# A mixture-of-experts router: top two by maximum and first place, with exact bf16 one-hot products

## What was changed

The top two are found by two rounds of maximum, equality and first place (the first of equal values wins, by the largest of `NE - r`); `pick` holds the one-hot of each choice, and `chosen` is their sum, in bf16. The counts' `ones` and triangle (`before_b`, copied by GpSimd) are bf16. The one-hot tiles are bf16; the choice number is split in two columns (120 times the block, and the token), and the gate into three bf16 parts, which are multiplied behind the numbers by a second run of sixteen products and added up in `slot_gate`. The gates and the list of experts are worked out at other places of VectorE's order. Several small tiles move in the arena.

```diff
-        cmp_a = cut(10624, 512).rearrange("p (t e j) -> p t e j", t=NT, e=NE)
-        cmp_b = cut(11136, 512).rearrange("p (t e j) -> p t e j", t=NT, e=NE)
...
-        row_hot = cut(2560, TOPK * NT * P).rearrange("p (i r) -> p i r", i=TOPK * NT)
-        tile_hot = cut(4608, TOPK * NT * 2 * NSLOT).rearrange("p (i w s) -> p i w s", i=TOPK * NT, w=2)
+        row_hot = cut(3072, TOPK * NT * P // 2).bitcast(BF16).rearrange("p (i r) -> p i r", i=TOPK * NT)
+        tile_hot = cut(4608, TOPK * NT * 5 * NSLOT // 2).bitcast(BF16).rearrange("p (i w s) -> p i w s", i=TOPK * NT, w=5)
+        tile_is = cut(5376, TOPK * NT * NSLOT // 2).bitcast(BF16).rearrange("p (i s) -> p i s", i=TOPK * NT)
+        gate_parts = cut(5632, 24).bitcast(BF16).rearrange("p (w i) -> p w i", w=3)[0:TT]
+        before_b = cut(10880, TT // 2).bitcast(BF16)[0:TT]
...
-        ones = sb("ones", [TT, TT])
+        ones = sb("ones", [TT, TT], BF16)
...
+            pe.wait_ge(before_set, 1)
             pe.wait_ge(route_step, CHOSEN)
...
-            mm = pe.matmul(pos, before, chosen, start=False, stop=True, skip_group_check=True)
+            mm = pe.matmul(pos, before_b, chosen, start=False, stop=True, skip_group_check=True)
             mm.then_inc(count_done, 1)
 
-            keep_warm(pe, 15)
-
-
-            for i in range(TOPK * NT):
-                if i % NT == 0:
-                    pe.wait_ge(hot_set, i // NT + 1)
-                mm = pe.matmul(ps[:, 6, 0:2 * NSLOT], row_hot[0:TT, i, :],
-                               tile_hot[0:TT, i, :, :].rearrange("p w s -> p (w s)"),
-                               start=(i == 0), stop=(i == TOPK * NT - 1))
-            mm.then_inc(turned_to_slots, 1)
-            keep_warm(pe, 18)
+            keep_warm(pe, 14)
+
+
+            def to_slots(columns, out):
+                for i in range(TOPK * NT):
+                    if i % NT == 0:
+                        pe.wait_ge(hot_set, i // NT + 1)
+                    mm = pe.matmul(out, row_hot[0:TT, i, :],
+                                   tile_hot[0:TT, i, columns, :].rearrange("p w s -> p (w s)"),
+                                   start=(i == 0), stop=(i == TOPK * NT - 1))
+                return mm
+
+            to_slots(slice(0, 2), ps[:, 6, 0:2 * NSLOT]).then_inc(turned_to_slots, 1)
+            keep_warm(pe, 8)
+            pe.wait_ge(gate_hot_set, 1)
+            to_slots(slice(2, 5), ps[:, 5, 0:3 * NSLOT]).then_inc(gates_turned, 1)
+            keep_warm(pe, 10)
...
-            cube = [TT, NT, NE, NE]
-            step(dve.tensor_tensor(cmp_a[0:TT], over(prob, 2, cube), over(prob, 3, cube), ALU.is_equal))
-            step(dve.tensor_tensor(cmp_a[0:TT], cmp_a[0:TT], over(lower, 1, cube), ALU.mult))
-            step(dve.tensor_tensor(cmp_b[0:TT], over(prob, 2, cube), over(prob, 3, cube), ALU.is_gt))
-            step(dve.tensor_tensor(cmp_a[0:TT], cmp_a[0:TT], cmp_b[0:TT], ALU.add))
-            step(dve.tensor_reduce(rank, cmp_a[0:TT], AX.X, ALU.add))
             step(dve.memset(chosen[:, NT, :], 0.0))
-            step(dve.tensor_scalar(chosen[:, 0:NT, :], rank, float(TOPK), None, ALU.is_lt))
+            flat = [TT, NT, NE]
+            for n in range(TOPK):
+                rest = left if n else prob
+                step(dve.tensor_reduce(top, rest, AX.X, ALU.max))
+                step(dve.tensor_tensor(order, rest, over(top, 2, flat), ALU.is_equal))
+                step(dve.tensor_tensor(order, order, over(first_no, 1, flat), ALU.mult))
+                step(dve.tensor_reduce(first, order, AX.X, ALU.max))
+                step(dve.tensor_tensor(pick[:, n, :, :], order, over(first, 2, flat), ALU.is_equal))
+                if n == 0:
+                    step(dve.scalar_tensor_tensor(left, pick[:, 0, :, :], -2.0, prob, ALU.mult, ALU.add))
+            dve.tensor_tensor(chosen[:, 0:NT, :], pick[:, 0, :, :], pick[:, 1, :, :], ALU.add).then_inc(route_step, 1)
+            steps += 1
             assert steps == CHOSEN
-            for n in range(TOPK):
-                step(dve.tensor_scalar(pick[:, n, :, :], rank, float(n), None, ALU.is_equal))
+            step(dve.tensor_tensor(picked[:, 1], pick, over(prob, 1, [TT, TOPK, NT, NE]), ALU.mult))
+            step(dve.tensor_reduce(gates, picked[:, 1], AX.X, ALU.add))
             dve.wait_ge(count_done, 1)
...
-            step(dve.tensor_tensor(picked[:, 1], pick, over(prob, 1, [TT, TOPK, NT, NE]), ALU.mult))
-            step(dve.tensor_reduce(gates, picked[:, 1], AX.X, ALU.add))
             hot = [TT, TOPK * NT, NSLOT]
-            step(dve.tensor_tensor(tile_hot[0:TT, :, 0, :], over(slot_tile, 2, hot), over(tile_no, 1, hot), ALU.is_equal))
-            step(dve.tensor_tensor(tile_hot[0:TT, :, 1, :], tile_hot[0:TT, :, 0, :], over(gates, 2, hot), ALU.mult))
-            step(dve.tensor_tensor(tile_hot[0:TT, :, 0, :], tile_hot[0:TT, :, 0, :], over(choice_no, 2, hot), ALU.mult))
+            step(dve.tensor_tensor(tile_is[0:TT], over(slot_tile, 2, hot), over(tile_no, 1, hot), ALU.is_equal))
+            step(dve.tensor_tensor(tile_hot[0:TT, :, 0, :], tile_is[0:TT], over(choice_no, 2, hot), ALU.mult))
+            step(dve.tensor_scalar(tile_hot[0:TT, :, 1, :], tile_is[0:TT], token_no, None, ALU.mult))
             dve.wait_ge(places_set, 1)
...
+            step(dve.tensor_copy(gate_parts[:, 0, :], gates))
+            step(dve.tensor_tensor(gate_left, gates, gate_parts[:, 0, :], ALU.subtract))
+            step(dve.tensor_copy(gate_parts[:, 1, :], gate_left))
+            step(dve.tensor_tensor(gate_parts[:, 2, :], gate_left, gate_parts[:, 1, :], ALU.subtract))
+
+            dve.wait_ge(turned_to_slots, 1)
+            number, work, empty = slot_work[:, 0, :], row_work[:, 0, :], row_work[:, 1, :]
+            step(dve.tensor_scalar(number, ps[:, 6, 0:NSLOT], float(TT), None, ALU.mult))
+            step(dve.tensor_tensor(number, ps[:, 6, NSLOT:2 * NSLOT], number, ALU.add))
+            step(dve.tensor_scalar(work, number, T + 0.5, -float(T), ALU.is_gt, ALU.mult))
+            step(dve.scalar_tensor_tensor(work, number, -1.0, work, ALU.add, ALU.add))
+            dve.tensor_scalar(row_in[:, :], work, 0.0, None, ALU.max).then_inc(rows_in_set, 1)
             step(dve.tensor_tensor(ended, over(ends, 1, [TT, NHALF, NE]), over(half_no, 2, [TT, NHALF, NE]), ALU.is_le))
             step(dve.tensor_reduce(expert_f, ended, AX.X, ALU.add))
             dve.tensor_scalar(expert_of[:, :], expert_f[0:1, :], NE - 1.0, None, ALU.min).then_inc(experts_set, 1)
-
-            dve.wait_ge(turned_to_slots, 1)
-            number = ps[:, 6, 0:NSLOT]
-            work = slot_work[:, 0, :]
-            step(dve.tensor_scalar(work, number, T + 0.5, -float(T), ALU.is_gt, ALU.mult))
-            step(dve.scalar_tensor_tensor(work, number, -1.0, work, ALU.add, ALU.add))
-            dve.tensor_scalar(row_in[:, :], work, 0.0, None, ALU.max).then_inc(rows_in_set, 1)
-            empty = slot_work[:, 1, :]
+            for w in range(3):
+                i = dve.tensor_tensor(tile_hot[0:TT, :, 2 + w, :], tile_is[0:TT], over(gate_parts[:, w, :], 2, hot), ALU.mult)
+            i.then_inc(gate_hot_set, 1)
             step(dve.tensor_scalar(empty, number, 0.0, None, ALU.is_equal))
             step(dve.tensor_tensor(empty, empty, dump_row, ALU.mult))
-            dve.tensor_copy(slot_gate[:, :], ps[:, 6, NSLOT:2 * NSLOT])
             dve.scalar_tensor_tensor(row_out[:, :], number, -1.0, empty, ALU.add, ALU.add).then_inc(rows_out_set, 1)
...
             for part in range(2):
                 stage_up(0, part, e, first=True)
+            dve.wait_ge(gates_turned, 1)
             dve.memset(hid_T[HALF:P, :, 5, :], 0.0)
+            dve.tensor_copy(slot_gate[:, :], ps[:, 5, 0:NSLOT]).then_inc(gates_set, 1)
+            for n in range(1, 3):
+                dve.wait_ge(gates_set, n)
+                dve.tensor_tensor(slot_gate[:, :], slot_gate[:, :], ps[:, 5, n * NSLOT:(n + 1) * NSLOT],
+                                  ALU.add).then_inc(gates_set, 1)
+            dve.wait_ge(gates_set, 3)
...
+            pool.wait_ge(route_const_in, 32)
+            pool.tensor_copy(before_b, before).then_inc(before_set, 1)
             pool.wait_ge(rows_stored, 16 * NC)
```

More of the change, by code:

```diff
@@ L45 @@
 TT = 120
-LOGITS_LESS, CHOSEN = 2, 12
+LOGITS_LESS, CHOSEN = 2, 18
 LEVEL_STEPS = 8
@@ L123, in build @@
         norm = small(72, 16).rearrange("p (n t) -> p n t", n=2)
-        rank = small(88, 64).rearrange("p (t e) -> p t e", t=NT)
-        chosen = small(152, 72).rearrange("p (t e) -> p t e", e=NE)
+        order = small(88, 64).rearrange("p (t e) -> p t e", t=NT)
+        chosen = small(152, 36).bitcast(BF16).rearrange("p (t e) -> p t e", e=NE)
+        first = small(188, 8)
         pick = small(224, 128).rearrange("p (n t e) -> p n t e", n=TOPK, t=NT)
@@ L138, in build @@
         gates = small(1152, 16)
-        slot_work = cut(6528 + 1168, 2 * NSLOT).rearrange("p (n s) -> p n s", n=2)
```

(30 more changed lines are left out.)

## What the kernel has to compute

```python
scores = jax.nn.softmax(xt @ router_w, axis=-1)
expert_weights, expert_idx = jax.lax.top_k(scores, TOP_K)
h = jax.nn.gelu(jnp.einsum('td,edf->tef', xt, w1), approximate=False) * jnp.einsum('td,edf->tef', xt, v1)
y = jnp.einsum('tef,efd->ted', h, w2)
yk = jnp.take_along_axis(y, expert_idx[:, :, None], axis=1)
out = jnp.sum(expert_weights[:, :, None] * yk, axis=1) + bias
```

## Where the time went without the edit

| what | value |
| --- | --- |
| time, median of 3 | 629.9 us (628.65 to 631.5) |
| the profiled execution, its own time | 629.37 us |
| its span | 627.6 us |
| TensorE busy | 577.8 us (92%) |
| VectorE busy | 323.4 us (52%) |
| chain that ended last | PE 77%, DVE 9%, issue 7%, ACT 3%, DMA 2% |
| granted TensorE clock, 262 to 278 us | 0.70 |
| the same, 278 to 292 us | 0.85 |
| the same, 292 to 305 us | 0.87 |

### Profiler output for the unedited kernel

How to read it: one execution, slowest core, us unless ns; L and a number is a source line. 1 busy time by engine, 2 the same in 40 slices (tenths; PEclk the granted TensorE clock), 3 DMA queues, 4 the chain that set the end, 5 groups by cost and what they waited for, 6 DMA issues and landing times.

```text
span 627.6 us, 13726 instructions
## 1 busy us (share of the span) xinstructions
PE 577.8 (92%) x5498; PEld 373.4 (59%) x5499; DVE 323.4 (52%) x520; ACT 229.3 (37%) x360; POOL 100.3 (16%) x79
## 2 busy tenths in 40 slices
PE   9998999999999998978999999999998985489887
PEld 6755665656566565676455555555566754476674
DVE  1345454434645444454444334443435689963696
ACT  0243343343334333410244433443321262465435
POOL 0011121111112111002112221222130004422102
PEclk9999999999999999959999999999998997599899
DMA  8104143150414310021111000010018000000001
GB/s 340 49 1 177 36 159 113 79 192 17 177 33 159 112 80 17 15 64 46 64 35 33 33 25 25 33 34 29 18 44 245 1 2 1 2 1 2 0 1 63
DMA packets 11468, 40.12 MB, mean 64 GB/s; under 512 B 2090, under 2 KB 5858, under 8 KB 10162
## 3 DMA queue, kind: packets, MB, share of 16 engines
q1 hardware_dynamic: 9617, 34.76, 15.7%
q0 software_dynamic: 1824, 4.98, 2.4%
HBM read 35.28 MB, written 4.46 MB: 63 GB/s over the span
## 4 chain that ended last, share of the span: by engine, by line
PE 77%; DVE 9%; issue 7%; ACT 3%; DMA 2%; POOL 1%; DVEq 0%; SPq 0%; POOLq 0%; ACTq 0%
PE ps L624 15%; PE ps L456 9%; PE ps L526 9%; PE ps L659 8%; PE ps L279 6%; PE ps L481 4%; PE ps L470 3%; PE ps L643 2%; PE ps L506 2%; PE ps L730 2%; PE ps L431 2%; PE ps L493 2%; DVE arena L1145 2%; PE ps L263 2%; PE ps L271 2%
## 5 line engine op out<-in xcount | busy, mean ns | idle before, releaser
L624 PE MATMUL ps<-experts,arena 128*64 x304 | 98.7, 469 | 1.2 <-ACT arena L953 1.2
L628 PE MATMUL ps<-arena 128*64 128x352 f32 x288 | 93.6, 469 | 0.0
L456 PE MATMUL ps<-hn,arena 128*128 128x480 f32 x192 | 83.9, 579 | 3.6 <-ACT arena L876 1.0
L279 PE MATMUL ps<-mean_w 128*128 128x128 f32 x454 | 63.7, 305 | 5.9 <-ACT experts L1076 2.9
L624 PEld LDWEIGHTS ps<-experts,arena 128*64 128x64 f32 x304 | 40.5, 138 | 43.9 <-issue 39.5
L279 PEld LDWEIGHTS ps<-mean_w 128*128 128x128 f32 x454 | 60.9, 217 | 8.4 <-issue 4.2
L1124 DVE TENSOR_TENSOR arena<-ps,arena 128x480 f32<-128x480 f32 x32 | 19.6, 652 | 88.0 <-PE ps L470 88.0
L456 PEld LDWEIGHTS ps<-hn,arena 128*128 128x128 f32 x192 | 34.5, 190 | 42.5 <-issue 32.8
L1555 POOL TENSOR_TENSOR arena<-arena,stat 128x960 f32<-128x960 f32 x16 | 28.8, 1798 | 186.5 <-DVE stat L1137 186.5
L526 PE MATMUL ps<-arena 128*128 128x480 f32 x128 | 55.7, 578 | 1.5 <-DMA arena<-w_out_dram 1.5
L659 PE MATMUL ps<-experts,arena 128*64 x228 | 53.2, 383 | 0.7 <-DVE arena L1277 0.7
(11 more groups left out here) (210 smaller groups left out, 912.7 us busy)
## 6 DMA issues: line engine op xcount, KB each, us to landing
experts<-experts_dram SPq DMA_DIRECT2D x8, 2176.0 KB, 8.8
arena<-w_qkv_dram SPq DMA_DIRECT2D x8, 512.0 KB, 3.6
arena<-w_out_dram SPq DMA_DIRECT2D x8, 256.0 KB, 2.6
arena<-ys SPq DMA_DIRECT2D x4, 480.0 KB, 6.9
experts<-w_up_dram SPq DMA_DIRECT2D x1, 1024.0 KB, 10.8
experts<-w_down_dram SPq DMA_DIRECT2D x1, 1024.0 KB, 14.1
arena<-x_patches_dram SPq DMA_DIRECT2D x2, 480.0 KB, 4.7
arena<-x_patches_dram SPq DMA_DIRECT2D x1, 960.0 KB, 7.3
```

Source lines behind the costliest of these rows:

```text
L279: pe.matmul(bank(b, P), mean_w[:, :], mean_w[:, :], start=True, stop=True)
L456: mm = pe.matmul(bank(banks[n]), w_qkv[:, k, col:col + P], hn[:, k, c * GC:(c + 1) * GC, 0:GRP], start=(k == 0), stop=(k == DK - 1))
L624: mm = pe.matmul(ps[0:HALF, j, 0:FH], x_T[:, b, k, 0:HALF], experts[:, e, k * 2 * F + j * FH:k * 2 * F + (j + 1) * FH], start=(k == 0), st ...
L628: mm = pe.matmul(ps[HALF:P, j, 0:FH], x_T[:, b, k, HALF:P], up_b[:, k, j * FH:(j + 1) * FH], start=(k == 0), stop=(k == DK - 1))
```

## Timing with the edit

New time over old: 0.9898, so faster.

| kernel | time, median | range | ratio to the kernel before |
| --- | --- | --- | --- |
| before (20 runs) | 631.8 us | 628.65 to 638.72 | |
| changed (20 runs) | 625.77 us | 622.88 to 630.08 | 0.9898, interval 0.9871 to 0.9925 |

The medians differ by 6.0 us. The two profiled executions (629.37 and 626.34 us by their own times) differ by half of what the medians do.

A forecast was written before the change was run, and what follows sets the result against it. One serial chain from the router's logits to the first gathered tile was taken as the bound: rows 6.1 us earlier, less 1.6 for late TensorE, plus 0.1 for clock, gives 4.6 off: 625.3 us, range 622.3 to 628.8.

The forecast's parts named there:

- Selection: Router's choice of the top two: five wide operations and one short give way to about twelve small ones, saving 0.8 us.
- Counts: Router's count products on TensorE: twenty f32 instructions become ten bf16 ones at 0.1 us each, saving 3.1 us.
- Slot numbering: Numbering on VectorE: two gate operations leave the chain and bf16 tiles may cost a little less, saving 0.8 us.
- Slot product: 32 f32 instructions taking 3.77 us become sixteen bf16 ones, mainly waiting for the second one-hot tile: about 2.0, saving 1.8.
- TensorE held by gates and warming: Before the first gathered tile: TensorE is free 7.4 us after the slot product, rows arrive at 5.8, so 1.6 late.
- the added operations: Two more small operations before the gather's indices, costing 0.4 us.
- The clock in the first expert tile: TensorE not idling before the first tile may keep its clock up there (0.87 before): 0.1 us set for it.
- The forecast rival: At the lower clock, bf16 products near f32 price and warming spend the head's gain: about 631 us; no separate chance given.

## Looking back

### Why the prediction came out right

The main cause: the chain from VectorE's first operation on the logits to the first expert product, in which VectorE, TensorE and the gather wait for one another, got 5.87 us shorter in the profiled executions (26.26 to 20.39). The count products that became bf16 saved 3.08 of it, and the slot products that did so 1.98. The medians of the time differ by 6.0 us (631.8 to 625.77, ratio 0.9898, 0.9871 to 0.9925). Putting single parts back showed the sizes in that chain: the counts in f32 again lengthened it by 3.05 us and the time by 3.1; the slot and gate products in f32 again, with the ten warming products behind them left out, by 3.54 us; the cube of comparisons again by 0.74 us. With only the counts in bf16 in the kernel before, the chain became 2.93 us shorter. So the counts' share of the chain is shown from both sides. The share of the slot products is read from the pair of profiles and supported by that one variant, which has f32 gate products that neither kernel has.

What the chain loses reaches the end, as far as the traces show. In all eight profiles (both kernels and six variants) the code from the second tile's transposes to the next attention took 190.1 to 191.0 us, and from there to the end 135.8 to 137.3.

That the forecast of 625.3 us lies within 0.5 of the median is partly luck. It took 4.6 us off 629.9, the median of three runs; the 20 runs of the same kernel have 631.8, and the saving was 6.0.

The steps of the prediction, one by one:

- Selection, said to save 0.8: it saved 0.66 in the profiles, and the cube put back cost 0.76. Right. Twelve small operations at 0.26 us from start to start replaced five wide ones at 0.72 and one of 0.2.
- Counts, said to save 3.1: 4.39 us became 1.31, a saving of 3.08. The estimate of 0.1 us for one short bf16 product was right: the ten started 0.1 apart (277.16 to 278.05). This was at the low clock (0.50) before as well as after, so the saving does not rest on the clock.
- Slot numbering, said to save 0.8: 0.81. The gain lies in the gate operations that left the chain and one operation with a constant that fell to 0.31; the comparison and the product of two tiles still took 0.47 and 0.48 with bf16 tiles, and the row one-hots 2.36 as before.
- Slot product, said to save 1.8: 1.98. It now waits for VectorE's second one-hot tile.
- TensorE held by gates and warming, said to cost 1.6 beside 0.4 for the added operations: indices and gather together grew by only 0.74 (5.37 to 6.11). The forecast had TensorE free 7.4 us after the slot product: 3.7 until the gates' tiles are there, 1.3 for sixteen products, 2.4 for warming. It was 6.11: 3.35, 0.45 and 2.31 from start to start. The 1.3 stood on no row of the profile; the sixteen took 0.61 us, at the full clock. The wait itself is real: without the ten warming products behind the gates' products the transposes waited for the rows alone, which came after 5.26 us instead of the 5.8 said, and the chain was 0.77 us shorter. This term was mis-sized, by about 1.3 us.
- The clock in the first expert tile, put at 0.1: it was 1.69 us in the profiled pair (6.58 at a clock of 0.74, 4.89 at 1.00). Without the ten warming products the first tile took 6.30 at 0.77, and of the eight profiles only that one and the kernel before have the low clock there, the two where TensorE had waited 1.3 us for the first rows. So the low clock goes with that idle time, by one profile of each kernel. It is not shown as a cause of the gain in time: without the ten warming products the time, 625.54 us in four runs, is not distinguishable from the changed kernel's, and five more warming products in the kernel before brought no faster time (ratio 1.0023, 0.998 to 1.0066). In the one execution of that variant that was profiled, the second longest of ten, the first tile had its full clock, but the warming met the low one and held TensorE.

The two mis-sized terms lie on the same side: with the measured sizes of both, the sum is 7.5 us instead of 4.6. The profiled pair saved that much in chain and first tile (5.87 + 1.69) and lost 4.5 of it in code that is the same in both. The medians show 6.0. The forecast rival, that products at the low clock and the warming eat the head's gain, did not come about: the counts ran at 0.50 of the clock and still took 1.31, and the warming behind them ended 0.6 us before the first one-hot tile was there. Its mechanism can occur, though: in the execution profiled with the slot products in f32, whose code up to there is the changed kernel's, those warming products ran at 0.50, took 6.03 us instead of 4.87 and held the slot product for 0.41 us after that tile was there.

What stays open: the median times of single variants do not add up as their chains do. The counts alone in bf16 brought the time to 625.82 us, as low as the whole change, though its chain is 2.94 us longer; the slot products in f32 brought 633.51, 7.7 above, with a chain 3.54 longer. The profiles show where single executions differ: ahead of the router (its logits' products begin after 265.2 to 268.6 us) and in those products (3.47 or 6.46), in TensorE code that no variant changed. So the profiled execution with only the counts in bf16 took 626.13 us and the changed kernel's 626.34, though the chain of the first is 2.94 longer: its logits' products were 2.99 shorter. The mean granted clock goes with the times (medians of the runs: 0.954 for the kernel before, over 42 runs beside the variants, 0.957 for that with f32 slot products, 0.962 for the changed one). Part of the 6 us may thus be clock that the shorter f32 work gave back elsewhere, or that came back by chance; one profile of each kernel cannot split it.

### What to carry to other kernels

Where engines wait for one another in a short series, exact small integers and one-hot tiles multiplied in bf16 instead of f32 can be a cheap gain: here the counts took 1.31 us instead of 4.39. Price such a change event by event along the chain, and check which engine comes last at its end: what was moved out of the chain (gates, warming) can become the last one. Before comparing two profiles, look at the granted clock in code that did not change.

### What the runs showed of the hardware

Unchanged code at an unchanged place met either clock. The 32 instructions of the logits' products took 3.4 us at the full clock (2.4 GHz) in two of the eight profiles and 6.42 at the low one (1.2 GHz) in the other six; in all eight TensorE had idled for about 1.5 us some microseconds earlier. That is a difference of 3 us, beside a change worth 6 us. The Trainium skill, page "TensorE: Matmul & The Clock Gate", section "What's actually happening", says that the clock has these two levels only and that where it changes varies from run to run of one kernel; the traces agree, with clocks of 0.50 and 1.00 in the windows and means between them only where a stretch holds a change.

The clock also fell where TensorE had not paused. With only the counts in bf16 in the kernel before, the slot product ran at 1.00 (busy 3.80 of 3.80 us), and the f32 warming products right behind it (busy 5.53 of 5.53) at a mean of 0.69.

A bf16 product is not cheaper by one fixed factor. Two f32 instructions of a count (64 columns) took 0.41 us at the low clock (3.30/16 each) and a bf16 one 0.10 (by the starts of the ten); at the full clock two f32 instructions of the slot product (38 columns) took 0.24 (3.77/32 each) and a bf16 gate product (57 columns) 0.04 (0.61/16).

GpSimd took longer to issue an indirect DMA while VectorE worked on wide tiles. In the kernel before, the first two issues, with VectorE's copies beside them, and the third, without (timeline):

```profile
289.92 1.82 POOL L1565 DMA_INDIRECT arena<-hs,row_in  x1 [42.85 <-DVE row_in L1253]
290.72 1.70 DVE L1290 COPY arena<-experts 128x1408 f32 x2 [1.11 <-issue]
292.04 1.19 POOL L1565 DMA_INDIRECT arena<-hs,row_in  x1 [0.30 <-issue]
...
294.96 0.95 POOL L1565 DMA_INDIRECT arena<-hs,row_in  x1 [1.72 <-PE ps L616]
```

In the changed kernel the same issue meets three tiles of 304 columns instead of the copies, and the next one nearly nothing:

```profile
287.39 1.30 POOL L1596 DMA_INDIRECT arena<-hs,row_in  x1 [28.44 <-DVE row_in L1273]
...
287.52 1.23 DVE L1278 TENSOR_TENSOR arena<-arena 120x304 bf16<-120x304 bf16 x3
...
288.99 0.95 POOL L1596 DMA_INDIRECT arena<-hs,row_in  x1 [0.30 <-issue]
```

The issue of the first gather took 1.82 or 1.83 us in the three profiles that have the copies beside it, and 1.30 in the five where the gates' tiles stand between (bf16 tiles in four, f32 in one). These 0.52 us are a gain that the prediction did not have. The Trainium skill, page "SBUF — State Buffer", section "SBUF: two separate sides", says that VectorE in some of its modes and GpSimd hold one pair of ports by turns, each for a whole instruction. The 0.95 against 1.82 us agree with that; no run here took the copies away alone.
